# Edge sums of the second pass moved partly into the attention halves of two layers

**Profile.** One profiled execution on the slowest core, in us unless ns is written; L12 is line 12 of the kernel. 1 busy time (PEld: TensorE's weight loads), 2 busy tenths in 40 slices (PEclk: granted clock), 3 DMA queues, 4 the chain that ended last, 5 costly groups with the idle time before them and its releaser, 6 DMA issues. The chain is left out here.

```text
span 8881.8 us, 97601 instructions
## 1 busy us (share of the span) xinstructions
PE 6009.4 (68%) x27387; PEld 4962.7 (56%) x27387; DVE 3396.2 (38%) x10495; ACT 1490.7 (17%) x3524; POOL 3330.1 (37%) x3355
## 2 busy tenths in 40 slices
PE   0111126666999998111128998998899889959999
PEld 0001015554777776010017877877777777748888
DVE  8210126664444443000016236345533544333332
ACT  0000001110111111000004224112311321103333
POOL 2777740005555556777750000542144124500000
PEclk9655567887999999555559999999999999979999
DMA  0000002113333335000001001221122112330000
GB/s 30 15 10 12 10 28 71 59 60 104 96 96 94 97 96 76 1 3 1 1 25 38 14 26 38 80 77 58 50 78 75 48 59 75 76 85 11 7 7 8
DMA packets 285973, 420.76 MB, mean 47 GB/s; under 512 B 86188, under 2 KB 226734, under 8 KB 285742
## 3 DMA queue, kind: packets, MB, share of 16 engines
q0 software_dynamic: 134960, 235.20, 10.8%
q1 hardware_dynamic: 150782, 182.85, 6.5%
HBM read 344.01 MB, written 73.80 MB: 47 GB/s over the span
## 5 line engine op out<-in xcount | busy, mean ns | idle before, releaser
L829 POOL DMA_INDIRECT sb_rows<-scratch_xn,sb_row_of x1760 | 1685.9, 958 | 2969.5 <-PE bank L1920 1406.0
L818 POOL DMA_INDIRECT scratch_sorted<-sb_FREE x1564 | 1617.8, 1034 | 684.3 <-issue 522.8
L860 ACT ACTIVATE sb_HT<-bank,sb_cols 128x250 f32<-128x250 f32 x1900 | 781.6, 466 | 3774.5 <-remote 1228.6
L1885 PE MATMUL bank<-sb_work_FT,sb_W 128*128 128x250 f32 x4800 | 1124.7, 386 | 66.1 <-ACT sb_work_QF L860 53.6
L1885 PEld LDWEIGHTS bank<-sb_work_FT,sb_W 128*128 128x128 f32 x4800 | 932.4, 196 | 206.3 <-ACT sb_work_QF L860 62.3
L1874 PE MATMUL bank<-sb_W,sb_HT 128*125 128x256 f32 x4400 | 982.0, 380 | 42.3 <-issue 38.9
L1874 PEld LDWEIGHTS bank<-sb_W,sb_HT 128*125 128x125 f32 x4400 | 828.7, 188 | 169.3 <-issue 40.3
L1874 PE MATMUL bank<-sb_W,sb_work_FT 128*125 128x256 f32 x2400 | 597.4, 405 | 432.5 <-issue 372.0
L1874 PEld LDWEIGHTS bank<-sb_W,sb_work_FT 128*125 128x125 f32 x2400 | 481.1, 202 | 529.8 <-issue 449.4
L2084 PE MATMUL bank<-sb_FREE,sb_HT 128*125 128x256 f32 x1600 | 417.6, 402 | 297.6 <-issue 248.4
L2063 PE MATMUL bank<-sb_work_FT,sb_FREE 128*128 128x250 f32 x1600 | 457.1, 402 | 185.6 <-issue 180.3
(11 more groups left out here) (274 smaller groups left out, 7024.4 us busy)
## 6 DMA issues: line engine op xcount, KB each, us to landing
sb_rows<-scratch_xn,sb_row_of POOLq DMA_INDIRECT x1760
scratch_sorted<-sb_FREE POOLq DMA_INDIRECT x1564
scratch_qT<-sb_work_QF SPq DMA_DIRECT2D x100, 250.0 KB
sb_work_QF<-scratch_qT SPq DMA_DIRECT2D x100, 250.0 KB
sb_work_XC<-in_x SPq DMA_DIRECT2D x50, 250.0 KB
sb_work_ZT<-scratch_xn SPq DMA_DIRECT2D x50, 250.0 KB
sb_W<-in_L_mix_W SPq DMA_DIRECT2D x9, 1024.0 KB
scratch_xn<-sb_work_ZT SPq DMA_DIRECT2D x25, 250.0 KB
```

The source lines that it names most:

```text
L818: nc.gpsimd.indirect_dma_start(out=sorted_d[e], out_offset=bass.IndirectOffsetOnAxis(ap=pos[e][0:n, c:c + 1], axis=0), in_=rec[e][0:n, 2 * ...
L829: nc.gpsimd.indirect_dma_start(out=rows[:, t % RING, 0:D], out_offset=None, in_=table, in_offset=bass.IndirectOffsetOnAxis(ap=row_of[:, t: ...
L860: return nc.scalar.activation(dst, source, func, **k)
L1885: ins = nc.tensor.matmul(dst[:, b, :], w[:, k0 + k, 128 * (b0 + b):128 * (b0 + b) + 128], source[:, k, :], start=(n == 0), stop=(n == 2 * ...
```

**Timings so far.**

| what | value |
|---|---|
| time, median of three (lowest, highest) | 8887.4 us (8884.26, 8889.54) |
| profiled execution: its own time, its span | 8883.57 us, 8881.8 us |
| granted TensorE clock over the span | 0.847 |
| TensorE matmuls busy | 6009.4 us (68%) |
| VectorE busy | 3396.2 us (38%) |
| ScalarE busy | 1490.7 us (17%) |
| GpSimd busy | 3330.1 us (37%) |
| the matmuls of the turns (L1920), busy | 459.2 us |
| the additions of the turns (L1435), busy | 186.2 us |

**Reference program.**

```python
xn = _layernorm(x, axis=-1)
x = x + _L1_gnn_ref(xn, src, dst, deg_isqrt[:, None], L1_gnn_weight) + _L1_mix_ref(xn[None], ...)[0]
# _L1_gnn_ref
agg = x.at[targets].add(x[sources])
h = norm * agg
return h @ weight
# _L1_mix_ref, for each of 4 layers
h = _layernorm(x, ln1_g[i], ln1_b[i])
x = x + _linear_attn(h, Wq[i], Wk[i], Wv[i], Wo[i], bo[i])
h = _layernorm(x, ln2_g[i], ln2_b[i])
x = x + (jax.nn.gelu(h @ W1[i] + b1[i], approximate=False) @ W2[i] + b2[i])
```

**Patch.** The number of turns to a step becomes 2 in B1.1, 1 in A1.2, 2 in B1.2, 2 in A1.3 and 2 in B1.3 (9 over the phases, as 3 x 3 was). The step of A1 gets the calls that do up to two turns: on VectorE the one-hot matrices ahead of the key maximum, the additions of the first turn and the one-hots of the second between the query subtraction and the query sum, the additions of the second ahead of the context; on TensorE a half turn each after the values, after the key transposes (two halves in a row), and after the context. The taking of the records moves from the start of A1.1 to the start of B1.1.

```diff
-TURNS = {f"B1.{n}": 3 for n in range(1, LAYERS)}
+TURNS = {"B1.1": 2, "A1.2": 1, "B1.2": 2, "A1.3": 2, "B1.3": 2}
...
+                    one_hots_beside(phase, i, 0)
                     for s in slots:
                         wait(dve, pe_done.done(phase, "k", i, s))
                         nc.vector.tensor_reduce(KM[:, s, :], pfeat(PB[s]), AX.X, ALU.max)\
...
                         nc.vector.tensor_tensor(heads(QT[s]), heads(ptok(PA[s])), per_head(s), ALU.subtract)\
                             .then_inc(*dve_done.add(phase, "qsub", slots, s))
+                    add_groups_beside(phase, i, 0, 0, 4)
+                    one_hots_beside(phase, i, 1)
                     for s in slots:
                         wait(dve, act_done.done(phase, "qexp", i, s))
...
                             .then_inc(*dve_done.add(phase, "q", slots, s))
+                    add_groups_beside(phase, i, 1, 0, 4)
                     wait(dve, pe_done.done(phase, "ctx", i))
...
                 if n:
                     enter(dve, f"A1.{n}")
-                if n == 1:
-                    dve.wait_ge(sums_zeroed, 1)
-                    take_records(1)
                 pairs_next(dve, begin_a1, body_a1)
...
                 dve.wait_ge(weights_loaded[f"B1.{n}"], weight_loads[f"B1.{n}"])
+                if n == 1:
+                    dve.wait_ge(sums_zeroed, 1)
+                    take_records(1)
...
                         tokens(ptok(PC[s]), FT[s], wv).then_inc(*pe_done.add(phase, "v", slots, s))
+                    sum_groups_beside(phase, i, 0, 0, 2)
                     for s in slots:
                         wait(pe, act_done.done(phase, "kexp", i, s))
...
                         ins.then_inc(*pe_done.add(phase, "kT", slots, s))
+                    sum_groups_beside(phase, i, 0, 2, 4)
+                    sum_groups_beside(phase, i, 1, 0, 2)
                     for s in slots:
                         wait(pe, act_done.done(phase, "kT", i, s))
...
                     ins.then_inc(*pe_done.add(phase, "ctx", slots))
+                    sum_groups_beside(phase, i, 1, 2, 4)
                     begin_next(i + 1, after)
```

**Effect.** The edit cost 1.2% of the run time.

The changed kernel takes 8995.58 us (median of 6; 8980.45 to 9001.92) against 8888.35 us (median of 6) for the kernel before on the same chip: a ratio of 1.0118, 95% interval 1.0105 to 1.0131, about 107 us slower.

What follows compares the result with a forecast made beforehand. It took B1 as bound by TensorE, A1 as having slack used up by waiting. A1's added 166 us less B1's saved 137 us gave 29 us slower; with some taken off, 8908 us, range 8850 to 8960 us.

Steps and rivals of the forecast that it cites:

- the sum: Whole kernel: 166 us added in A1 less 137 us saved in B1, 29 us slower before some was taken off.
- Taking a turn out of B1 saves 3.8 us a step, 137 us: B1.1 to B1.3, bound by TensorE: two half turns of 1.90 us fewer in each of 36 steps.
- A step of A1.2 grows by 4.3 us and of A1.3 by 9.5 us, 166 us in all: A1.2, A1.3: additions wait for half turns; in A1.3 TensorE also awaits the second one-hot; 12 steps each, 166 us.
- The strongest way to the other side: A1: VectorE's 2.75 us slack absorbs additions; steps grow 2.5 us (A1.2), 7.6 us (A1.3), 121 us; time about 8871 us.
- Taking the records only changes its place: Start of A1.1 to start of B1.1: the work of taking the records merely moves; nothing counted for it.

**Why the prediction was wrong.**

The forecast was 8908 us, 20 us slower, within 8850 to 8960 us. The measured time is 8995.6 us, 107 us slower. The direction was right and the size was not. A1.n and B1.n are the attention and the feed-forward half of layer n. A turn is the work on 1024 edges: eight row gathers on GpSimd, one making of one-hot matrices and four additions on VectorE, and two half turns of matmuls on TensorE; the change moves 12 of them into A1.2 and 24 into A1.3.

- *The main cause, which had no term in the sum:* the eight gathers of a turn, issued one behind another, hold back the signals with which TensorE tells the other engines that it is done, most of them until about the end of the run. Call it the hold. In A1, where every step passes through signals from TensorE to ScalarE and VectorE, the next step waits for it; in B1, whose steps are a dense row of matrix products, it costs less. Three measurements show the cause. With GpSimd's gathers replaced by a short write, and all else left, the changed and the earlier schedule take 8793.2 and 8786.8 us, 6.5 us apart and not 107. The earlier kernel with gathers alone added to A1.2 and A1.3, and no work for TensorE or VectorE, is 171 us slower (9027.5 against 8856.7 us on that chip); 153.6 us of it lie in those two phases, and nearly all of the rest is a wait for the added gathers at the start of B1.3. And the gathers account for 185.5 us of A1.2 and A1.3 in the changed kernel (346.6 + 428.2 against 254.6 + 334.7 us; 12.8 us of it are TensorE's waits for the rows themselves). In the B1 phases they cost the changed kernel about 20 us (from phases of different chips), and the earlier kernel about 70 us (8856.7 against 8786.8 us on one chip).
- *"Taking a turn out of B1 saves 3.8 us a step, 137 us":* right as the price of the matmuls. Without gathers the three phases save 129.4 us, 3.6 us a step. With them they saved 195.2 us. The price of the two half turns, 1.90 us each, left out what the gathers cost B1; why two turns to a step suffer so much less from them than three was not looked into.
- *"A step of A1.2 grows by 4.3 us and of A1.3 by 9.5 us, 166 us in all":* this was the step that failed. They grew by 9.9 and 16.7 us (118.3 and 200.0 us over 12 steps), 318.3 us in all. What the prediction argued for was the turn's own work in program order: additions that wait for half turns, and a second one-hot that TensorE then waits for. It is there: with the gathers left out A1.2 and A1.3 grow by 2.3 and 9.0 us a step, and TensorE waits 2.0 us a step of A1.3 for that one-hot (24.0 us over the phase). So 4.3 us was too much for one turn and 9.5 us close for two. The rest, 7.7 us a step in both, came with the gathers, for which the sum had no term. In the kernel before GpSimd had nothing to do in A1.2 and A1.3 (0.0 us busy from 6130 to 6350 us and from 6960 to 7180 us), so those phases could not show what gathers would do there.
- *The hold then costs clock as well.* In A1.2 the granted clock was 0.87 of full, while it was 1.00 in the middle of that phase before and without the gathers. In one step TensorE stood idle for 3.67 us until the queries' copy and then, mostly at 1.2 GHz, did in 5.58 us what took 3.65 us before; those matmuls were busy for 69.2 us in the phase and not 47.9 us. That is part of the hold's price and not a second cause: without the gathers they are busy for 46.7 us.
- *"The strongest way to the other side", VectorE's slack takes the additions in, 8871 us:* for one turn the slack did take them in (2.3 us a step without gathers against the 2.5 us named), for two it didn't (9.0 against 7.6). It could not decide the time, since the gathers are in neither reading.
- *"Taking the records only changes its place":* A1.1 became 3.4 us shorter; what it costs B1.1 was not measured apart and can't matter at this size.

What stays open is by which path the gathers hold the signals. It isn't the bytes: gathers of 16 rows in place of 128 left A1.2 at 345.4 us against 346.6 us. It isn't a gather in flight as such: four to a step, each issued after the last had landed, left A1.2 of the earlier kernel at 227.0 us against 228.3 us, where four in a row cost its A1.3 21.5 us (a single run). And it isn't TensorE's signals alone: with gathers alone added to A1.2 VectorE's chain of short instructions on its own results took 5.3 to 5.6 us in place of 3.6 us.

**What to carry to other kernels.**

Work that is moved beside a dense stage takes along everything that feeds it; price the feeding engine's instructions in the place where they go, above all in a stage that lives on signals handed from engine to engine, and don't take an idle engine there for a free one. Here 24 gathers to a step cost the stage packed with matrix products about 2 us a step, while 8 gathers cost a step of the chain of signals about 7 us. Where gathers must run beside such a chain, issuing each after the last has landed cost nothing here for four to a step, while the same four in a row cost 1.8 us a step (a single run). The changed kernel was not run with paced gathers, and eight to a step would take some 30 us (an estimate, 8 x (0.95 + 2.86) us from the rows of the paced gathers), longer than a step of the chain, so whether pacing makes this change pay is open.

**What the runs showed of the hardware.**

A run of indirect gathers on GpSimd delays TensorE's completion signals while TensorE goes on to its next instructions: in one step of A1.2 of the changed kernel the signals of five pieces of work, the first of which ends by its row at 6224.31 us, came together within 0.24 us at 6230.5 us, when the last of eight gathers landed. In between a signal of VectorE's passed at once: sent at 6228.62 us, it let TensorE load the weights at 6228.66 us. Not all of TensorE's signals wait for the end of the run: VectorE added the last group of that step's turn 3 us after its matmuls' row ends, in the midst of the run. And VectorE isn't spared in general: beside runs of eight gathers in A1.2 of the earlier kernel its chain of short instructions took 5.3 to 5.6 us in ten steps, and not 3.6 us.

The matmul rows don't show the delay; it shows in who starts late behind them. The Trainium skill says the same of the record (Perfetto Trace Analysis, "Summary: the profiler window per engine type"): a matmul's end in the profile is an estimate, and the true end and the signal's way are hidden. This trace agrees: the transposes' row ends at 6225.17 us, and the engine that waits for nothing else starts at 6230.55 us. So whether the matmuls themselves end late or only their signals are held can't be told from it.

The same section of the Trainium skill's Perfetto Trace Analysis says that a GpSimd DMA's row covers the writing of its descriptors and not the transfer. This trace agrees too: a paced gather's row lasts 0.95 us (6249.34 to 6250.29 us), and the next one, which waits for its landing, starts 2.86 us after that.
